# The low-rank product of the gates as two full-height fp32r products with remainders, in a one-core transformer layer

### What does this kernel compute?

```python
base = x @ W.T
proj = l2norm(x @ Wp.T + bp);  logits = proj @ l2norm(sim) * scale
lw = softmax(logits);  ret = where(arange(4) == argmax(lw), lw, 0)    # one gate for each row
l = stack([(x @ Wd_i.T) @ Wu_i.T for i in range(4)])                  # ranks 1, 2, 4, 8: 15 columns in all
res = sum(ret[..., None] * l)                                         # the low-rank product
return base + res
...
x = x + layernorm(attn(layernorm(x)))
x = x + layernorm(ffn(layernorm(x)))
```

### What was edited?

The gates are kept as two parts: a rounded part in fp32r in columns 0 to 14 of a lane, and the remainder in columns 15 to 29. For this the DVE multiplies twice (`gated` in fp32r and `gate` in fp32) and subtracts once (`gates_low`). The up weights are kept in two parts too: POOL builds, in pass 1, `wz_hi` and `wz_lo`, [128, 4 tiles, 128] each, with zeros outside a tile's own lane. `low_rank` then makes, for each half of the pair, two products over all 128 rows in fp32r, in place of one fp32 product over 64. This holds for pairs 0 to 6; pair 7 in the tail keeps the 64-row fp32 form. New semaphores link these steps.

```diff
             pool.wait_ge(ffn_loaded, 48)
             ups = ffn_raw[:, E:E + RANK].unsqueeze(1)
-            pool.tensor_copy(wu_raw[:, :, 0:2], ups[:, :, 0:2].to_broadcast([P, PT, 2]))
-            pool.tensor_copy(wu_raw[:, :, 2:4], ups[:, :, 3:8:4].to_broadcast([P, PT, 2]))
-            for _, lo, hi, at in REST:
-                last = pool.tensor_copy(wu_raw[:, :, lo:hi], ups[:, :, at:at + hi - lo].to_broadcast([P, PT, hi - lo]))
+            for at in (0, RANK):
+                pool.tensor_copy(wu_raw[:, :, at:at + 2], ups[:, :, 0:2].to_broadcast([P, PT, 2]))
+                pool.tensor_copy(wu_raw[:, :, at + 2:at + 4], ups[:, :, 3:8:4].to_broadcast([P, PT, 2]))
+                for _, lo, hi, first in REST:
+                    last = pool.tensor_copy(wu_raw[:, :, at + lo:at + hi], ups[:, :, first:first + hi - lo].to_broadcast([P, PT, hi - lo]))
...
                 if has(a - 1):
                     scaled_guards(a - 1)
+                if a == 1:
+                    pool.wait_ge(post_dve, 3)
+                    pool.tensor_tensor(wz_hi[:, :, :], up_hi[:, :].bitcast(F32).unsqueeze(1).to_broadcast([P, PT, E]),
+                                       block_hi[:, :].unsqueeze(2).to_broadcast([P, PT, E]), ALU.mult)
+                    pool.tensor_tensor(wz_lo[:, :, :], up_lo[:, :].unsqueeze(1).to_broadcast([P, PT, E]),
+                                       block_lo[:, :].unsqueeze(2).to_broadcast([P, PT, E]), ALU.mult).then_inc(wz_ready, 1)
...
+            dve.memset(block_hi[:, :], 0.0)
+            dve.memset(block_lo[:, :], 0.0).then_inc(blocks_zero, 1)
...
+            dve.wait_ge(blocks_zero, 1)
+            for t in range(PT):
+                dve.memset(block_hi[LANE * t:LANE * t + 2 * RANK, t:t + 1], 1.0)
+                dve.memset(block_lo[LANE * t:LANE * t + RANK, t:t + 1], 1.0)
...
-                dve.tensor_tensor(gated[:, :, 0:RANK], picked[:, :, :], rank_wide(total), ALU.mult).then_inc(gated_ready, 1)
+                dve.tensor_tensor(gated[:, :, 0:RANK].bitcast(F32R), picked[:, :, :], rank_wide(total), ALU.mult)
+                dve.tensor_tensor(gate[:, :, :], picked[:, :, :], rank_wide(total), ALU.mult).then_inc(gate_link, 1)
+
+            def gates_low(n):
+                dve.wait_ge(gate_link, n + 1)
+                dve.tensor_tensor(gated[:, :, RANK:2 * RANK], gate[:, :, :], gated[:, :, 0:RANK], ALU.subtract).then_inc(gated_ready, 1)
...
                 elif part == 2:
                     dve.wait_ge(post_mm, 2)
-                    for t in range(PT):
-                        rr = slice(LANE * t, LANE * (t + 1))
-                        last = dve.tensor_copy(wu_z[rr, t, :], ps_z0[rr, 0:E])
+                    dve.tensor_copy(up_hi[:, :], ps_z0[:, 0:E]).then_inc(up_link, 1)
+                    for t in range(2):
+                        rr = slice(LANE * t, LANE * t + RANK)
+                        dve.tensor_copy(wu_z[rr, t, :], ps_z0[rr, 0:E])
+                    dve.wait_ge(up_link, 1)
+                    last = dve.tensor_tensor(up_lo[:, :], ps_z0[:, 0:E], up_hi[:, :].bitcast(F32), ALU.subtract)
                     last.then_inc(post_dve, 1)
...
                     gates(a - 2)
                 if has(a + 3):
                     mean(a + 3)
+                if done:
+                    gates_low(a - 2)
+                if has(a + 3):
                     variance(a + 3)
...
             gates(LAST - 2)
             add_head(LAST, 2, 0)
+            gates_low(LAST - 2)
...
             gates(LAST - 1)
             end_length(0)
+            gates_low(LAST - 1)
...
             def low_rank(n):
                 pe.wait_ge(dt_out, n + 1)
+                if n == 0:
+                    pe.wait_ge(wz_ready, 1)
                 for k in range(2):
-                    r = slice(2 * k * LANE, 2 * (k + 1) * LANE)
-                    pe.matmul(z_of(n, k)[:, :, RW:ZW], gated_t[r, :], wu_z[r, 2 * k:2 * k + 2, :],
-                              start=False, stop=True, skip_group_check=True).then_inc(z_done, 1)
+                    z = z_of(n, k)[:, :, RW:ZW]
+                    pe.matmul(z, gated_t[:, :], wz_hi[:, 2 * k:2 * k + 2, :], start=False, stop=False, skip_group_check=True)
+                    pe.matmul(z, gated_t[:, :], wz_lo[:, 2 * k:2 * k + 2, :], start=False, stop=True,
+                              skip_group_check=True).then_inc(z_done, 1)
```

More of the change, by code:

```diff
@@ L108, in layer @@
         picked = sb("picked", [P, PT, RANK])
-        gated, gated_t = sb("gated", [P, PT, LANE]), sb("gated_t", [P, P])
+        gate, gated, gated_t = sb("gate", [P, PT, RANK]), sb("gated", [P, PT, LANE]), sb("gated_t", [P, P], F32R)
+        up_hi, up_lo, block_hi, block_lo = sb("up_hi", [P, E], F32R), sb("up_lo", [P, E]), sb("block_hi", [P, PT]), sb("block_lo", [P, PT])
+        wz_hi, wz_lo = sb("wz_hi", [P, PT, E], F32R), sb("wz_lo", [P, PT, E], F32R)
         sq_z, var_z, rsz = sb("sq_z", [P, PT, E]), sb("var_z", [P, PT]), sb("rsz", [P, PT])
@@ L161, in layer @@
         post_mm, post_dve, post_link, ups_ready = sem("post_mm"), sem("post_dve"), sem("post_link"), sem("ups_ready")
+        blocks_zero, up_link, wz_ready, gate_link = sem("blocks_zero"), sem("up_link"), sem("wz_ready"), sem("gate_link")
         link1, var1, pool1, rstd1 = sem("link1"), sem("var1"), sem("pool1"), sem("rstd1")
```

### Where does the old version spend its time?

The page is one execution under the profiler, slowest core; times in us unless marked ns, Lnnn a source line. Parts: engine busy times, 40 slices in busy tenths (PEclk is TensorE's granted clock), DMA queues, the critical chain, the costliest instruction groups (busy, mean ns, idle before and its releaser), DMA issues.

```text
span 147.1 us, 3147 instructions
## 1 busy us (share of the span) xinstructions
PE 133.4 (91%) x903; PEld 109.1 (74%) x903; DVE 128.9 (88%) x567; ACT 111.2 (76%) x376; POOL 86.8 (59%) x153
## 2 busy tenths in 40 slices
PE   0989689999989999999999999999999999997950
PEld 0567467888779878887989698879887987885730
DVE  6878869989797999999999999889988989899953
ACT  3656495886979699979987998799889948855360
POOL 6320905740929495949594958595855493357652
PEclk9999999999999999999999999999999999999996
DMA  2633240000000000200020002000200020000024
GB/s 85 194 102 99 74 136 3 7 0 0 2 4 0 2 0 0 71 4 0 2 71 7 0 0 71 4 0 0 71 7 0 2 71 0 4 0 0 2 71 143
DMA packets 5266, 4.83 MB, mean 33 GB/s; under 512 B 594, under 2 KB 5250, under 8 KB 5250
## 3 DMA queue, kind: packets, MB, share of 16 engines
q1 hardware_dynamic: 5104, 4.51, 9.7%
q10 hardware_dynamic: 146, 0.13, 0.3%
HBM read 2.54 MB, written 2.10 MB: 32 GB/s over the span
## 4 chain that ended last, share of the span: by engine, by line
PE 68%; DVE 19%; ACT 4%; issue 2%; POOL 2%; DMA 2%; POOLq 1%; DVEq 0%; ACTq 0%
PE ps_s L1321 9%; PE ps_a L1341 9%; PE ps_z L1364 5%; PE ps_b L1341 4%; PE ps_c L1341 4%; PE ps_a L1331 4%; PE ps_b L1331 2%; PE ps_s L1352 2%; PE ps_c L1310 2%; PE ps_z L1377 2%; DVE neg_max L677 2%; PE ps_s L1310 2%; PE ps_c L1331 2%; PE ps_b L1291 2%; PE ps_d L1300 2%
## 5 line engine op out<-in xcount | busy, mean ns | idle before, releaser
L439 ACT ACTIVATE probs<-ps_s,neg_max 128x256 f32<-128x256 f32 x60 | 25.2, 484 | 9.7 <-DVE neg_max L677 9.7
L677 DVE TENSOR_REDUCE neg_max<-ps_s 128x2 f32<-128x512 f32 x30 | 20.3, 683 | 2.3 <-PE ps_s L1321 2.3
L697 DVE SCALAR_TENSOR_TENSOR x_all<-y_all,rsy,x_all 128x128 f32<-128x128 f32 x32 | 16.6, 544 | 1.5 <-POOL rsy L294 0.7
L1321 PE MATMUL ps_s<-qk_t 64*128 64x256 f32 x120 | 17.1, 403 | 0.0
L1341 PE MATMUL ps_a<-v_all,probs_t 128*128 128x129 f32 x120 | 16.5, 280 | 0.0
L1341 PEld LDWEIGHTS ps_a<-v_all,probs_t 128*128 128x128 f32 x120 | 14.6, 191 | 2.0 <-issue 2.0
L1321 PEld LDWEIGHTS ps_s<-qk_t 64*128 64x128 f32 x120 | 10.4, 187 | 5.0 <-issue 4.3
L306 POOL TENSOR_TENSOR std<-ve,root 128x4 f32<-128x4 f32 x7 | 7.1, 1013 | 9.1 <-DVE ve L718 9.1
L279 POOL TENSOR_TENSOR turn<-qk,sin_x 128x256 f32<-128x256 f32 x15 | 11.0, 732 | 2.4 <-ACT qk L425 2.3
L282 POOL TENSOR_TENSOR qk<-qk,cos_x 128x256 f32<-128x256 f32 x15 | 11.3, 752 | 1.2
L294 POOL TENSOR_TENSOR rsy<-var_y,power 128x4 f32<-128x4 f32 x6 | 6.1, 1023 | 9.4 <-ACT sq_y L450 9.4
(11 more groups left out here) (341 smaller groups left out, 432.0 us busy)
## 6 DMA issues: line engine op xcount, KB each, us to landing
x_all<-x SPq DMA_DIRECT2D x7, 256.0 KB, 2.7
out<-x_all SPq DMA_DIRECT2D x7, 256.0 KB, 2.2
x_all<-x SPq DMA_DIRECT2D x2, 128.0 KB, 2.7
out<-x_all SPq DMA_DIRECT2D x2, 128.0 KB, 1.7
w_raw<-w_attn ACTq DMA_DIRECT2D x1, 128.0 KB, 2.7
w_raw<-w_attn SPq DMA_DIRECT2D x1, 128.0 KB, 2.8
bo_bp<-vectors SPq DMA_DIRECT2D x1, 80.0 KB, 3.6
ffn_raw<-w_ffn SPq DMA_DIRECT2D x1, 71.5 KB
```

The source lines that it names most:

```text
L439: last = act.activation(probs[:, u, j, :], scores_of(n, u)[:, j * T:(j + 1) * T], ACT.Exp, bias=neg_max[:, u, j:j + 1])
L677: dve.tensor_reduce(neg_max[:, u, :], scores_of(n, u)[:, :].rearrange("p (j k) -> p j k", j=TILES), AX.X, ALU.max, negate=True).then_inc(m ...
L697: dve.scalar_tensor_tensor(x_all[:, rows(n, t)], y_all[:, n * PT + t, 0:E], rsy[:, t:t + 1], x_all[:, rows(n, t)], ALU.mult, ALU.add).then ...
L1321: last = pe.matmul(scores_of(n, 2 * b + h)[:, j * T:(j + 1) * T], qk_t[r, b, 0, j * P:(j + 1) * P], qk_t[r, b, 1, :], start=True, stop=True)
```

### How fast was the old version?

| what | value |
|---|---|
| time, median of 3 runs (lowest to highest) | 148.81 us (148.78 to 148.84) |
| profiled execution: its own time, its span | 148.89 us, 147.1 us |
| mean granted clock of the PE, share of full speed | 0.992 |
| busy: PE, DVE, ACT, POOL | 133.4, 128.9, 111.2, 86.8 us |
| chain that ended last: PE, DVE, ACT | 68%, 19%, 4% of the span |

### What was predicted before the run?

The prediction took the chain of waits to lie on the PE where the change acts; 0.5 us once, zero for passes 3 to 6 and 0.25 us in the tail made about 0.7 us more: 149.5 us, between 148.6 and 150.1 us.

### Did it help?

The kernel needs nearly the same time, 0.23% more.

The changed kernel takes 149.19 us (149.09 to 149.5, 16 runs) against 148.85 us for the kernel before on the same chip; the ratio is 1.0023, with a 95% interval of 1.0016 to 1.0031. It is slower by 0.34 us.

The account below looks back on a forecast made before the run.

Parts of the forecast that it names:

- Little of that reaches the end: Passes 2 to 6: of up to 0.9 us less PE work, most becomes a wait in front of the x2 transposes.
- The DVE's lead: At the x2 transposes: the last residual ends at 72.02 us, PE starts at 72.13 us, so DVE is 0.1 us ahead.
- The PE's saving: Low-rank product: four fp32r products, 0.48 us, replace 0.70 us; 0.15 to 0.2 us less in each of passes 2 to 6.
- POOL's products: Building two arrays of 512 elements in a row on POOL: about 2.9 us, into a gap of 1.06 us.
- 0.5 us once: Pass 2: inverse lengths, factors and rope come about 0.8 us late, delaying DVE and the turning of x2 by 0.5 us.
- passes 3 to 6 at zero together: Passes 3 to 6: 0.26 us more DVE work, mostly taken by its short waits; net effect put at zero.
- The tail's 0.25 us: In the tail, with the chain on the DVE: two extra gate operations of pair 6 add 0.25 us.
- the larger of its two costs: Of the two lasting costs, 0.5 us from POOL's lateness in pass 2 and 0.25 us in the tail, the former.

### Why was the prediction right in its direction and range, and which steps missed?

The forecast was 149.5 us, between 148.6 and 150.1 us, slower. Measured were 149.19 us, 0.34 us more than before, where 0.7 us more was forecast.

**The main cause.** The new product gets the PE through its stretch 0.24 us sooner in each of five passes, 1.2 us in all, and almost none of it comes through: at the start of the sixth pass's x2 transposes (the PE's turning of the residual rows) the changed kernel is 0.1 us ahead. These transposes wait for the DVE's residual rows, which do not depend on the low-rank product, and in the kernel before the DVE was just in time with them: the transposes' weight loads started 0.05 us behind the end of the last row. In the last two passes the PE of the changed kernel waits 0.25 and 0.27 us for that row, which is its gain. Behind the sixth pass 0.35 us is lost, from 0.1 us ahead to 0.25 us behind at the last DVE operation (144.60 us, before 144.35 us), since the remainders of the gates stand on the DVE's chain there: with the remainders of the tail's two pairs left out the kernel took 148.56 us, 0.63 us less than the changed one. The spans (147.1 and 147.4 us) account for 0.3 of the 0.34 us.

**"Little of that reaches the end" held.** That the shorter product turns into a wait ahead of the transposes is seen in the two waits above, and was tested from both sides. With the DVE's remainder work taken out of the five passes, the time was 149.25 us: no gain, so the extra DVE work alone was not what held the passes. With one of the residual rows moved away from POOL's rotary operations and the remainder work kept, it was 148.96 us: the PE then waited, for 2.4 us in five passes, for the remainder's subtraction ahead of turning the gates. With both, it was 147.19 us, 0.8 to 0.9 us less than the kernel before with the same move (147.99 us), and the passes fell from 14.56 to 14.31 us: the PE's gain came through in full. So two paths on the DVE held it, that of the residual rows first and that of the gates right behind.

**The DVE's lead was read as 0.1 us, and was none.** It was taken from the start of the transposes (72.13 us) against the end of the last row (72.02 us). Their weight loads start at 72.07 us already, as close behind the row as where the PE waits for it (0.05 and 0.06 us). The conclusion stood, and more sharply.

**The PE's saving was mis-sized**, 0.15 to 0.2 us forecast and 0.24 us measured, and it lies elsewhere. The four products were put at 0.48 us against 0.70 us (which is 0.22 us, and 1.1 us in five passes, where 0.9 us was written); by the chain of waits they take 0.59 us against 0.63 us, as the first takes 0.24 us and not 0.12 us. The other 0.20 us was not in the forecast: the weight loads of the next group stood 0.33 us behind the 64-row products, and no longer do.

**POOL's products were mis-sized, and "0.5 us once" did not stay.** Two products of 512 elements were put at 2.9 us from 0.73 us for 256; they took 2.05 us. The inverse lengths came 0.84 us late, the factors of the residual rows 0.41 us and the rotary operations 0.44 us, where all were put at 0.8 us. The DVE did not wait for the inverse lengths: it was late by then, since one of its small operations (`below`) took 0.73 us in place of 0.20 us beside POOL's second product. Pass 2 came 0.4 us late all the same, but passes 3 and 4 made it good: the late DVE reached the residual rows at a moment when the pair ran in 1.08 us beside POOL, in place of 1.7 us, and the PE's shorter product then counted. The step that failed is "passes 3 to 6 at zero together", by which these passes neither gain nor lose and the 0.5 us stands; together they gave back 0.5 us (0.38 us behind at pass 2, 0.1 us ahead at pass 6).

**The tail's 0.25 us was right only as a sum, by luck.** Two extra gate operations of pair 6 were to cost it. With them and those of pair 5 left out the end came 0.59 us earlier, 0.24 us of it pair 5's and 0.35 us pair 6's; the rest of the change brings the end 0.34 us earlier than before. Pair 5's share was overlooked: its gates have to be turned ahead of pair 6's routing on the PE, and the subtraction, put behind an output row of the attention, let the PE start that at 130.37 us, in place of 130.12 us without it. By place, then, the passes were to end 0.5 us behind and were 0.1 us ahead, and the tail was to lose 0.25 us and lost 0.35 us: the range was met with the larger of its two costs absent.

**What was read wrong in the profile before.** From 43 us on the chain was said to lie on the PE, which is right, but the wait of 0.8 us in pass 1, for the same residual rows, was passed over. With one of these rows earlier the kernel before takes 147.99 us, 0.89 us less, without any change to the low-rank product.

**What stays open.** POOL's lateness was not taken away cleanly: building the two arrays earlier in pass 1 took 149.21 us, but there they held up a residual row (0.98 us in place of 0.34 us) and pass 1 by 0.65 us, most of which later passes made good too. Of the 0.34 us by which the tail without remainders is shorter than before, 0.25 us is the wait of one DVE operation (`norm_e` at 137.75 us before) that is gone in the changed kernel; what ended that wait is not shown. And each trace is one execution, where the times of the changed kernel spread over 0.4 us: differences of 0.1 us between two traces are the least sure of the numbers here.

### What carries over to other kernels?

Ahead of a change that shortens the busiest engine, look at how far the next engine is ahead where that engine takes its results, and take it at the first instruction that needs them: here the weight loads followed the last residual row after 0.05 us, so a pass had nothing to gain, however long the PE's row of busy work is. Work that moves from one engine to another is priced at the place where the receiver has none to spare, here the tail, where two more operations of 0.13 us in each of two pairs cost 0.24 and 0.35 us. And when two engines slow each other, order decides: moving one DVE row away from POOL's work gained 0.89 us, more than the whole change was worth.

### What did the runs show of the hardware?

A residual row on DVE (128 by 128, two inputs in SBUF) takes 0.34 us alone, and a pair of them 0.61 us (at 133.46 us in the changed kernel) and 1.71 us beside POOL's rotary operations of 0.73 us. Where POOL was clearly first, the DVE's operation grew and ended 0.02 to 0.15 us after POOL's: one of 128 by 60, 0.40 us behind POOL's product `wz_lo`, from 0.20 to 0.73 us; one of 128 by 4, 0.06 us behind a rotary operation, from 0.15 to 0.72 us; a residual row, 0.21 us behind `wz_lo`, from 0.34 to 0.98 us. POOL's kept their length to 0.03 us (1.04 to 1.05 us, and 0.76 us against 0.73 us). When the DVE was first by 0.05 us, POOL's operation grew, from 0.73 to 0.88 us. The Trainium skill's page "SBUF — State Buffer", section "Who interferes with whom", states that a DVE instruction with two SBUF inputs contends with a GpSimd instruction that reads SBUF, that the ports which the two share are an exclusive lock, and that the order of issue decides which one is blocked. The traces agree where one start is clearly ahead, as in these cases; where the pair of rows took 1.71 and 1.73 us, in passes 5 and 6, the two starts lie 0.01 and 0.03 us apart, so that the order is not clear from them.

On POOL two products of 128 by 512 with broadcast inputs took 1.05 us each, where the rotary products of 128 by 256, which read by strides, took 0.73 us: between these two forms the time is not in proportion to the elements.
